# Graph attention over eight batches: the aggregation starts without a seed, and the first two batches are staged in another order

### Which function is being tuned?

```python
def reference(x, adj, a0, a1, a2, a3):          # x (8, 1024, 128) f32, adj (8, 1024, 1024) int32
    h = jnp.maximum(_layernorm(x, axis=-1), 0.0)
    def edge_score(a):
        s = jnp.einsum('bid,bjd->bij', h * a, h)
        return jax.nn.leaky_relu(s, 0.2)
    alpha = jnp.where(adj == 1, edge_score(a0), -9e15)
    ...                                          # adj == 2, 3, 4 pick the scores of a1, a2, a3
    alpha = jax.nn.softmax(alpha, axis=-1)
    return x + jnp.matmul(alpha, h)
```

### What does the change do?

The banks are no longer seeded: the first block of a bank starts the sum, the row sums of `h` on GpSimd and the six matmuls go, and a row sum below 2^-72 is replaced by 2^-72 before the reciprocal, so that the last test sends rows without a code to the general program. The two steps ahead of the first aggregation go: the loop begins at step 10 with the aggregation of the first tile, and the second batch's nine score pieces are made in steps 11 to 15. In the head GpSimd packs four tiles before the second batch's factors and makes those in one go; a fourth slot for `adj` lies in a buffer of exponentials that is not in use yet, so that the first batch's codes load at once; the loads of later `x` and `adj` come behind the transposes of the codes. The sign step of the first two batches' low parts moves from ScalarE to VectorE, and the second batch's transposes use another bank. The maximum of a batch is spread by one matmul of the column of maxima, read as a square by broadcasting, with the identity; the copy goes, and the shift is computed with its sign turned, in one operation less.

The diff, cut to its core (the slot of `adj`, the sums of the last batch and the test are left out):

```diff
+    FIRST = T + 2
+    SECOND_PIECES = {11: (0,), 12: (1, 2), 13: (3, 4), 14: (5, 6), 15: (7, 8)}
...
     def pieces(s):
 
         c, r = s // T, s % T
+        if c == 1:
+            return [PIECES + k for k in SECOND_PIECES.get(s, ())]
         return [c * PIECES + k for k in ((0, 1) if r == 0 else (r + 1,))]
 
     def at_step(s, lag):
 
-        if 0 <= s - lag + 1 < T:
-            return s - lag + 1
-        return s - lag if T <= s - lag < G else None
+        return s - lag if 0 <= s - lag < G else None
...
+        first_adj = e_sb[:, 2, 0:2 * N].bitcast(I32).rearrange("p (a n) -> p a n", a=2)
         FIRST_TURN = (turn[:, :], acc[:, 2])
+        SECOND_TURN = (turn[:, :], scores[:, 0])
...
-                for u in range(ADJ_SLOTS):
+                for u in range(HT):
                     load_adj(u)
-                load_adj(ADJ_SLOTS)
                 for g in range(T):
                     turn_codes(g)
-                    if g == 1:
-                        load_x(2)
-                    if g == 3:
-                        load_adj(ADJ_SLOTS + 1)
-                load_adj(ADJ_SLOTS + 2)
-                load_x(3)
-                for i, a in enumerate((a1, a2, a3)):
-                    eng.dma_start(a_col[:, i + 1:i + 2], a.rearrange("(d o) -> d o", o=1)).then_inc(other_a_loaded, 16)
-                for u in range(ADJ_SLOTS + 3, T):
+                load_x(2)
+                for u in range(HT, T - 1):
                     load_adj(u)
                 for s in range(T, LAST):
                     if s < G:
                         turn_codes(s)
-                    if s % 2 and (s + 7) // 2 < G // 2:
-                        load_adj((s + 7) // 2)
-                    if s in (10, 14):
-                        load_x({10: 4, 14: 5}[s])
+                    if s % 2 and (s + 5) // 2 < G // 2:
+                        load_adj((s + 5) // 2)
+                    if s in (9, 15, 18):
+                        load_x({9: 3, 15: 4, 18: 5}[s])
...
-                def halve_rows(c):
-
-                    rows = h_sb[:, c % HS]
-                    eng.wait_ge(h_ready, (c + 1) * T)
-                    if c:
-                        eng.wait_ge(summed, c)
-                    eng.tensor_tensor(hs4[:, :, :], rows[:, 0:4, 0:D + 1], rows[:, 4:8, 0:D + 1], ALU.add).then_inc(halved, 1)
-
-                def sum_rows(c):
-                    eng.wait_ge(halved, 2 * c + 1)
-                    eng.tensor_tensor(hs4[:, 0:2], hs4[:, 0:2], hs4[:, 2:4], ALU.add).then_inc(halved, 1)
-                    eng.wait_ge(halved, 2 * c + 2)
-                    eng.tensor_tensor(hs1[:, 0:D + 1], hs4[:, 0], hs4[:, 1], ALU.add).then_inc(summed, 1)
-
-                def round_sum(c):
-
-                    eng.wait_ge(summed, c + 1)
-                    if c:
-                        eng.wait_ge(seeded, c)
-                    eng.tensor_copy(hs_hi[:, :], hs1[:, :]).then_inc(rounded, 1)
-                    eng.wait_ge(rounded, 2 * c + 1)
-                    eng.tensor_tensor(hs_lo[:, :], hs1[:, :], hs_hi[:, :].bitcast(F32), ALU.subtract).then_inc(rounded, 1)
+                def norm_factors_of(c):
+
+                    eng.wait_ge(mv_ready, (c + 1) * T)
+                    eng.wait_ge(shift_ready, 2 * c)
+                    if c >= 2:
+                        eng.wait_ge(h_ready, (c - 1) * T)
+                    at = c % 2
+                    eng.tensor_scalar(neg_mean[:, :], mv[:, at, :, 0], -1.0, 0.0, ALU.mult, ALU.add).then_inc(moments_ready, 2)
+                    eng.tensor_scalar(var_eps[:, :], mv[:, at, :, 1], EPS, 1.0, ALU.add, ALU.mult).then_inc(moments_ready, 2)
+                    eng.wait_ge(moments_ready, 4 * c + 4)
+                    eng.tensor_tensor(rstd[:, at], var_eps[:, :], neg_half[:, :], ALU.pow).then_inc(rstd_ready, 2)
+                    eng.wait_ge(rstd_ready, 2 * c + 2)
+                    eng.tensor_tensor(shift[:, at], neg_mean[:, :], rstd[:, at], ALU.mult).then_inc(shift_ready, 2)
...
                 for g in (0, 1):
                     pack(g)
-                for half in range(2):
-                    norm_factors(1, half, mv_ready, moments_ready, rstd_ready, shift_ready)
-                for g in range(2, T):
+                for g in (2, 3):
                     pack(g)
-                halve_rows(0)
-                sum_rows(0)
-                round_sum(0)
+                norm_factors_of(1)
+                for g in range(4, T):
+                    pack(g)
                 pack(T)
-                norm_factors(2, 0, mv_ready, moments_ready, rstd_ready, shift_ready)
                 pack(T + 1)
                 for s in range(T, LAST):
                     c, r = s // T, s % T
@@ -501,15 +497,13 @@
                             add_x(b, 0)
                         if r == 6:
                             add_x(b, 1)
-                    if r == 0 and c + 1 < B:
+
+                    if c > 1 and r == 0 and c + 1 < B:
                         norm_factors(c + 1, 1, mv_ready, moments_ready, rstd_ready, shift_ready)
-                    if r == 2 and c + 2 < B:
+                    if r == (5 if c == 1 else 2) and c + 2 < B:
                         norm_factors(c + 2, 0, mv_ready, moments_ready, rstd_ready, shift_ready)
-                    if r == 1 and c < B:
-                        halve_rows(c)
-                    if r == 7 and c < B:
-                        sum_rows(c)
-                        round_sum(c)
+                    if s == 8:
+                        norm_factors_of(2)
...
                 def turn_h(c, half):
                     eng.wait_ge(h_ready, c * T + (half + 1) * HT)
 
-                    bank = FIRST_TURN[half] if c < 2 else turn
-                    if c == 1:
-                        eng.wait_ge(split, half + 1)
-                    elif c:
+                    bank = turn
+                    if c == 0:
+                        bank = FIRST_TURN[half]
+                    elif c == 1:
+                        bank = SECOND_TURN[half]
+                        eng.wait_ge(split, 1)
+                        eng.wait_ge(leaky_ready, PIECES)
+                    else:
                         eng.wait_ge(split, 2 * c + half)
                     for j in range(HT):
                         ins = eng.transpose(bank[:, j * P:(j + 1) * P], h_sb[:, c % HS, half * HT + j, 0:D], ident[:, :])
@@ -538,8 +536,9 @@
 
                 def spread_max(b):
 
-                    eng.wait_ge(wide_ready, b + 2)
-                    eng.transpose(left[:, N - P:N], wide[:, :], ident[:, :]).then_inc(spread, 1)
+                    eng.wait_ge(lane_max_ready, b + 1)
+                    eng.matmul(left[:, N - P:N], lane_max[:, 0:1].to_broadcast([P, P]), ident[:, :], start=True,
+                               stop=True).then_inc(spread, 1)
 
...
-                def add_seed(b):
-
-                    eng.wait_ge(rounded, 2 * b + 2)
-                    for k, tiles in enumerate(BANKS):
+                def await_bank(n, i):
+
+                    if n % T == 0 and i % PER_BANK == 0:
+                        b = n // T
                         if b:
-                            eng.wait_ge(evicted, 3 * (b - 1) + k + 1)
-                        else:
-                            eng.wait_ge(lo_ready, 4)
+                            eng.wait_ge(evicted, len(BANKS) * (b - 1) + i // PER_BANK + 1)
+                        elif i == 0:
+
+                            eng.wait_ge(split, 2)
                             eng.wait_ge(leaky_ready, PIECES)
-                        n = len(tiles)
-                        for part, sums in enumerate((hs_lo, hs_hi)):
-                            ins = eng.matmul(acc[:, k, 0:n * W], tiny[:, :], sums[:, :].unsqueeze(1).to_broadcast([P, n, W]),
-                                             start=(part == 0), stop=False, skip_group_check=True)
-                    ins.then_inc(seeded, 1)
 
                 def add_block(n, i):
 
+                    await_bank(n, i)
                     return eng.matmul(acc_block(i), pm[:, n % PS, i * P:(i + 1) * P], h_sb[:, n // T % HS, n % T, 0:D + 1],
-                                      start=False, stop=(n % T == T - 1), skip_group_check=True)
+                                      start=(n % T == 0 and i % PER_BANK == 0), stop=(n % T == T - 1), skip_group_check=True)
 
...
-                eng.wait_ge(zeroed, 6)
+                eng.wait_ge(zeroed, 4)
                 for i in range(PIECES):
                     score(i)
                     if i == 1:
                         spread_a()
+                spread_max(0)
                 turn_h(1, 0)
-                spread_max(0)
-                turn_h(1, 1)
-                for s in range(T, LAST):
+                for s in range(FIRST, LAST):
                     c, r = s // T, s % T
                     if s < G:
                         for i in pieces(s):
@@ -644,12 +639,12 @@
                         spread_max(c - 1)
```

(172 more changed lines are left out.)

### What does the profiler show before the change?

One profiled execution on the slowest core, in us unless ns is written; L12 is line 12 of the kernel. 1 busy time (PEld: TensorE's weight loads), 2 busy tenths in 40 slices (PEclk: granted clock), 3 DMA queues, 4 the chain that ended last, 5 costly groups with the idle time before them and its releaser, 6 DMA issues.

```text
span 251.6 us, 5169 instructions
## 1 busy us (share of the span) xinstructions
PE 224.5 (89%) x1714; PEld 208.5 (83%) x1714; DVE 207.0 (82%) x517; ACT 164.2 (65%) x266; POOL 141.3 (56%) x188
## 2 busy tenths in 40 slices
PE   7775489899879999899989999899999999999960
PEld 7663279898769999799979898889999999999950
DVE  3657797976998899988998899889978989779681
ACT  2888974777785886697686768687687755181000
POOL 3899499126767649466756666666556373402400
PEclk9999569999999999999999999999999999999996
DMA  6999999999989969976999789986996563200212
GB/s 185 402 336 259 244 365 265 302 239 254 217 109 297 151 179 261 225 239 194 241 268 270 196 134 267 249 163 209 218 235 212 204 146 64 85 3 0 84 34 59
DMA packets 60813, 50.71 MB, mean 202 GB/s; under 512 B 36208, under 2 KB 52592, under 8 KB 60784
## 3 DMA queue, kind: packets, MB, share of 16 engines
q1 hardware_dynamic: 60784, 50.35, 81.7%
HBM read 37.75 MB, written 4.19 MB: 167 GB/s over the span
## 4 chain that ended last, share of the span: by engine, by line
PE 65%; DVE 18%; ACT 7%; issue 6%; POOL 1%; DMA 1%; ACTq 0%
PE acc L594 37%; PE scores L557 14%; PE left L573 9%; DVE e_sb L855 4%; DVE pm L891 4%; PE acc L588 3%; DVE odd L902 3%; DVE pm L896 2%; ACT below L730 2%; DVE stats L835 2%; PE turn L531 2%; DMA x_sb<-in_x 1%; ACT h_sb L708 1%; DVE mv L840 1%; ACT hT_hi L714 1%
## 5 line engine op out<-in xcount | busy, mean ns | idle before, releaser
L594 PE MATMUL acc<-h_sb,pm 128*128 128x129 f32 x1024 | 125.2, 276 | 1.6 <-DVE pm L896 1.3
L594 PEld LDWEIGHTS acc<-h_sb,pm 128*128 128x128 f32 x1024 | 119.5, 192 | 4.1 <-issue 4.0
L730 ACT ACTIVATE below<-scores 128x512 f32<-128x512 f32 x68 | 40.5, 597 | 46.0 <-PE scores L557 44.3
L405 POOL TENSOR_SCALAR w<-adj_sb 128x1024 int8<-128x1024 uint32 x44 | 47.4, 1083 | 36.4 <-DVE pm L891 33.0
L855 DVE CUSTOM_DVE_ANT_0 e_sb<-scores,below 128x512 f32<-128x512 f32 x68 | 46.6, 686 | 21.6 <-ACT below L730 21.4
L891 DVE TENSOR_TENSOR pm<-w_t,e_sb 128x1024 f32<-128x1024 int8 (+3 forms) x64 | 59.8, 936 | 1.9 <-ACT e_sb L735 1.7
L735 ACT ACTIVATE e_sb<-e_sb,neg_shift 128x1024 f32<-128x1024 f32 (+1 forms) x40 | 42.0, 1057 | 9.9 <-DVE neg_shift L873 9.9
L557 PE MATMUL scores<-hT_lo,haT_hi 128*128 128x512 f32 (+3 forms) x90 | 36.3, 404 | 6.3 <-ACT haT_lo L722 5.5
L896 DVE TENSOR_TENSOR pm<-w_t,left 128x128 f32<-128x128 int8 (+6 forms) x56 | 38.1, 681 | 2.7 <-PE left L573 2.5
L573 PE MATMUL left<-ident,e_sb 128*128 128x128 f32 x224 | 34.3, 275 | 5.8 <-DVE pm L896 5.7
L573 PEld LDWEIGHTS left<-ident,e_sb 128*128 128x128 f32 x224 | 26.2, 141 | 12.4 <-issue 10.1
(11 more groups left out here) (84 smaller groups left out, 226.6 us busy)
## 6 DMA issues: line engine op xcount, KB each, us to landing
adj_sb<-in_adj SPq DMA_DIRECT2D x32, 1024.0 KB, 6.2
x_sb<-in_x SPq DMA_DIRECT2D x7, 512.0 KB, 5.5
out<-o_sb SPq DMA_DIRECT2D x7, 512.0 KB, 3.8
w_t<-w SPq DMA_TRANSPOSE x64, 5.6
x_sb<-in_x SPq DMA_DIRECT2D x2, 256.0 KB, 3.1
out<-o_sb SPq DMA_DIRECT2D x2, 192.0 KB, 2.1
out<-o_sb SPq DMA_DIRECT2D x1, 128.0 KB, 1.8
a_col<-in_L_gnn_a SPq DMA_DIRECT2D x4, 0.5 KB, 5.8
```

The costliest lines, as they stand in the source:

```text
L405: eng.tensor_scalar(codes_of, adj_of, 1.0, 0.0, ALU.mult, ALU.add).then_inc(packed, 1)
L594: return eng.matmul(acc_block(i), pm[:, n % PS, i * P:(i + 1) * P], h_sb[:, n // T % HS, n % T, 0:D + 1], start=False, stop=(n % T == T - ...
L730: nc.scalar.activation(below[:, i % RS], score_bank(i), ACT.Relu, scale=SLOPE - 1.0).then_inc(below_ready, 1)
```

### What were the times without the change?

| what | before |
|---|---|
| time, median of 3 runs (lowest to highest) | 254.43 us (254.06 to 255.65) |
| the profiled execution: its own time, and its span | 253.75 us, 251.6 us |
| busy, share of the span: TensorE, VectorE, ScalarE, GpSimd | 89%, 82%, 65%, 56% |
| chain that ended last: TensorE, VectorE, ScalarE, issue | 65%, 18%, 7%, 6% |
| mean granted TensorE clock | 0.972 of full speed |

### What did the forecast say?

The prediction took TensorE's chain of waits, with VectorE's products between, to bound the later batches, and the head's order to bound the start: 254.43 - 5.5 (seeds) - 3.5 (head) = 245.4 us, range 241.0 to 250.5.

### What happened to the run time?

The changed kernel takes 2377.7 us, median of four runs (2376.8 to 2385.0), against 255.04 us before, median of four (254.06 to 256.20): 9.33 times as long, interval 9.28 to 9.38. The prediction was 245.4 us, 241.0 to 250.5.

The account below looks back on a forecast made before the run.

Parts of the forecast that it names:

- tenths: End of the kernel: the prediction said it changes only by tenths of a us, and gave it no term in the sum.
- strongest way to the other side: Squeezed second batch starves TensorE, late loads: head loses 9 us, seeds save 5.5, time near 258 us; chance of slower 0.07.
- The seven later seeds: Later batches, TensorE's chain: removing 7 x 0.97 = 6.8 us of seed matmuls was to save 5.5 us.
- a batch of about 26.6 us: Later batches: VectorE, busy 24.44 of 27 us, was said to have room for a period of about 26.6 us.
- The scores' passes: Head, ScalarE: with the sign step and two normalised tiles gone from there, these were to start about 1.8 us earlier.
- The first product: Head: the first tile's product, at 29.45 us before, was to start near 27 to 28, when the turned codes are there.
- the first aggregation: Head: was to follow the first tile's product at once, some six us earlier than before.
- kept 3.5 us: Head: gain counted in the sum, after part of the some six us from the earlier aggregation goes back.
- VectorE's extra work: Head: three score pieces, the third batch's statistics and half a split come after the aggregation, on VectorE busy 20.98 of 26 us.

### Why was the prediction wrong?

**Main cause.** The time is that of a second program behind the streamed one. Without the seed a row of `adj` with no entry has the sum 0; the change replaces that by 2^-72, whose reciprocal 2^72 lies above the bound 2^71 of the last test, so a single such row raises the flag, and the general program computes all eight batches again. Of the 8192 rows drawn, 1128 have no 1 (13.8%; with one in 512 set, the chance for a row is (511/512)^1024 = 13.5%). With the bound of that one test raised fourfold, and nothing else altered, the changed kernel took 247.7 us instead of 2377.7 (it then leaves the rows without a code at x): the flag of the sums alone is worth 2130 us. With the seed put back alone it took 253.9 us. And the kernel before, its test turned so that it runs the general program too, took 2405.6 us.

**The step that failed.** The prediction summed only the stages of the streamed program, 254.4 - 5.5 - 3.5 = 245.4, and gave the end of the kernel "tenths"; its strongest way to the other side was a starved head that ends near 258. It put the branch at the end at nothing without a word. But the change altered what that branch tests, and what decides it stood ahead of the sum: entries that are 1 once in 512, a replaced sum below the bound, and the description of the change itself, by which the last test sends rows without a code to the general program. What stood there instead of tenths was the general program, with 2141 us behind the streamed part. No row of the profile before can show this; the inputs can. Every other error is small beside it.

**The seed in the streamed part: the mechanism was right, the size too large.** The seven later seeds, 0.97 us each on TensorE's chain, were to bring 5.5 of their 6.8 us, with VectorE leaving room for a batch of about 26.6 us. With the bound raised a middle batch fell from 27.54 to 26.92 us, with VectorE's products and shift on the chain where the seed had been. From the end of the first batch to the end of the span that kernel gains 4.1 us on the kernel before (of 5.9: spans of 251.6 and 245.7 us). Putting the seed back cost more, 6.2 us, but part of that seems to be a wait of another kind: with the seed back, a load of codes that the change issues later stands on the chain, and a middle batch takes 28.3 us, more than before the change. What the seed alone costs stays open between the two.

**The head: the mechanism was half right, the size wrong.** The scores' passes were to start 1.8 us earlier and did so by about 1.5 (13.67 against 15.19). The first product was to start at 27 to 28 us and started at 24.9, 4.5 us before its old place (25.9 with the bound raised); the first aggregation came some 10 us earlier (26.20 against 36.17). The prediction kept 3.5 us of this. At the end of the first batch 1.8 us were left (65.4 against 67.2 us), and with the seed in both kernels 0.7 (66.5); over the whole kernel the remaining change then measured 0.6 us, not told from nothing. The prediction let part of the gain go to VectorE's extra work. In the changed kernel's own execution the chain does go that way: the load of the third batch's x, 5.49 us long, then VectorE's statistics.

```profile
23.62 5.49 DMA x_sb<-in_x
...
29.35 1.45 DVE stats L826 x7
```

With the bound raised the chain goes another way, through a wait for loads: the second batch's codes were issued behind the transposes, GpSimd stood 10.3 us for them, the third batch's factors came out at 39 us behind that on the same engine, and ScalarE, waiting for the factors, held back the last exponentials of the first batch.

```profile
38.84 0.19 POOL shift L444
...
39.05 0.03 ACT h_sb L703
```

GpSimd's wait of 10.3 us stands in both executions, and in the first of them the chain passes it by; so which of the two ways binds is open. The early aggregation also ran at a low granted clock, 0.54 from 22.6 to 30 us, and took 3.64 us for its 16 matmuls where it had taken 1.80; before, TensorE had slow stretches of its own there (0.72), and no run shows what the clock cost on balance. The wait for codes is not one that a mere exchange removes: with two of those loads issued among the transposes, VectorE waited 7.7 us for the transposed codes and the kernel took 250.0 us (0.983 of the kernel before, 0.975 to 0.992, beside 0.976). The head's transposes also took longer to land, 6.2 us at the median instead of 4.7. That the transfers compete for the same time is my reading of this exchange; no run took the transfers away.

**The general program's price.** Its tiles run from engine to engine, 267 us a batch where the streamed program needs 27. TensorE's granted clock is 0.59 on average behind 242 us, against 0.97 ahead of it; the mean lies near the lower of its two levels, 1.2 of 2.4 GHz, and the engine waited in turn for ScalarE (375.2 us, 64 times) and VectorE (218.8 us, 128 times, at one place alone). A matmul of a product with the rows takes 428 ns there on average (128 columns) and 280 ns in the streamed part (129 columns). The Trainium skill's page "TensorE: Matmul & The Clock Gate" (What's actually happening) says that the slow clock is the default state and that activity releases it; this trace agrees, with 0.59 in the part that waits and 0.97 in the part that hardly does. The way into the branch is cheap here: 1.07 us pass from the last output's landing (241.38) to the first load of the general program (242.45), the reading of the flag included. The Trainium skill's page "Runtime: NRT & Kernel Launch" (Instruction fetch mechanics) says that a taken branch whose target is not among the pages already fetched stalls until it is; if that happens here on the engine that issues the loads, the stall lies within that 1.07 us, and the cost is the body of the branch, not the jump into it.

### What carries over to other kernels?

A kernel with a fast program and a general one has two times, and a change to what the fast one yields in rare cases changes which of them runs: before adding up stages, list the conditions that each test reads, see which of them the change touches, and count on the given inputs how often they come true. A term that looks like overhead, such as a seed of 2^-106, may be what keeps a common input out of the slow program; its price here was some 4 to 6 us and its worth 2130. And a product that starts earlier is not yet time saved: here a start some 4 us earlier left 0.7 us at the end of the first batch, so follow what the next loads and engines allow before keeping its gain.

### What did the runs show of the hardware that was not expected?

The general program took 2141 us (242 to 2383) in one profiled execution and 2153 us (250 to 2403) in another with the same instructions: VectorE, ScalarE and GpSimd were busy for the same time within 0.3 us, and TensorE's mean granted clock was 0.59 and 0.58. The changed kernel's own runs go the same way: 2385.0 us at a mean clock of 0.627, 2376.8 at 0.633 and 2377.7 at 0.634. So in these few runs of a part where TensorE waits again and again the mean clock differs from run to run, and the slowest run, by some tenths of a per cent, is the one with the lowest clock.
